# Masks of the self-attention's even heads moved from TensorE to VectorE, with new step tables for all engines

## The chip, the cores and the metric

One core of a Trainium2 chip runs the whole program, in one launch. The metric is the device time of that launch in microseconds (us). The engines are named as the profile names them: PE (TensorE, matmuls; PEld its weight loads), DVE (VectorE), ACT (ScalarE), POOL (GpSimd) and SP (SyncE, which issues the DMAs).

## The reference, cut to what matters

Four blocks in a row on x of 32 batch elements, each 256 x 256 (positions x channels), with a context of 120 x 256 per element.

```
x = L0(x, ctx)     # causal self-attention, cross-attention, feed-forward with gelu
x = L1(x, ctx, m)  # self-attention with the mask m, cross-attention, feed-forward with relu
x = L2(x, ctx, ctx, mask_b)   # cross-attention with a mask per element, 16 heads of 16
x = L3(x, ctx, ctx)           # cross-attention, 16 heads of 64
...
def _attention(q, k, v, mask):            # in L1, 16 heads of 16
    scores = einsum('bqhd,bkhd->bhqk', qh, kh) / sqrt(hd)
    if mask is not None:
        scores = where(mask != 0, finfo.min, scores)   # one 256 x 256 mask for all
    p = softmax(scores); out = einsum('bhqk,bkhd->bqhd', p, vh)
```

Behind each attention and feed-forward stands a residual sum with a layer norm.

## The kernel before, in words

The program makes three passes over the 32 elements: l0 and l1 are the first two blocks, l2 holds the last two. All matrices stay in SBUF during a pass; q, k and the maxima of the scores are split into bf16 parts that are stored to HBM ("spill") and loaded back in another layout ("stack").

What is done to one element in one pass is cut into steps, each named kind.key.number: `scores_exp.own.3` is the scores of the self-attention's fourth head (key "own"; "other" is the cross-attention in l0 and l1, "three" is L3's attention in l2). Every engine has a table of steps for each pass (`LISTS`, from line 56), written out by hand or by a planner: after the slash stands a number `at`, in units of one element's period. `Step` (line 298) makes it the place START + i + at of element i (`SPREAD` shifts some elements a little), and `run` sorts an engine's steps of all passes and elements by this place. So the steps of about four elements are interleaved on each engine. The numbers set the order alone: at run time an engine takes its steps in this order and waits only on semaphores, for the data of the step and for its buffers (classes `Count` and `Where`). A step that is ready early starts early, if the steps ahead of it on its engine are done.

The steps that matter here:

- **scores_exp** (PE line 1300, ACT line 742): scores of one head of 256 queries and keys, as two bf16 matmuls into one PSUM bank, keys on the partitions. Where `Att.on_pe(j)` is true a third matmul (line 1327) of the identity `identb` by `mask_less` adds -2^100 at masked places. ACT then takes the exponential (line 756) into one of 8 buffers of probabilities. In l2 a step holds two heads of 120 keys.
- **mask_probs** (DVE line 1025 and on, the operation in line 1038): where on_pe is false, the probabilities' minimum with a matrix that is 0 at masked places, in place in SBUF. In l1 before there is none. In l2 there are eight per element, against `m_cols`, the element's own mask, which the step mask.m makes (PE turns the mask, DVE copies it, line 952).
- **probs_v** (PE, helper `mm`, line 1140): probabilities by values, four heads a step; it waits for the exponentials of its heads and for their masks, where DVE makes them (semaphore masked_by_dve).
- **norm.3** (DVE line 927, two operations): the normalised x of the feed-forward in l1, and of L3 in l2; it releases **xb.3** on POOL (lines 615 and 619, two operations of 128 x 512: times gamma, plus beta). In l2 **xb.1**, two operations of the same form for L2's output, stands right behind it in POOL's queue.
- **negate_t** (PE line 1297): the turned maxima, once per element for "own".

A matmul in f32 is one row in the order and two records in the trace; one in bf16 is one of each. Below the tables, lines are three higher in the changed file.

```
class Att:
    def on_pe(self, j):
        return self.exp_on == "pe" or self.exp_on == "half" and j % 2 == 1
...
        for t in range(QT):
            ins = mm(bank[:, t * T:(t + 1) * T], ks[kq, at, t * P:(t + 1) * P], qs[kq, at, :], t == 0)
        if a.on_pe(j):
            ins = mm(bank[:, :], identb[:, :], mask_less[:, :, :].rearrange("p k t -> p (k t)"), False)
...
        p = probs[key][:, j % a.slots, :].rearrange("p (k t) -> p k t", k=QT)
        most = mask_cols[:, :, :]
    v.tensor_tensor(p, p, most, ALU.min).then_inc(masked_by_dve.sem, 1)
```

Of the kernel before, what the change touches and what calls it, by code (L numbers as in the profile page):

```python
# [46 lines left out]
START = {"l0": 0.0, "l1": 31.8284, "l2": 64.9766}  # L47

SPREAD = {
# [26 lines left out]
            ff_in.ff.3/3.5466 ff_in.ff.2/3.7171 ff_out.ff.0/3.8605 ff_out.ff.1/3.9361 ff_out.ff.2/3.9954 ff_out.ff.3/4.0581  # L76
        """,
# [28 lines left out]
            masks.l1.0/1.2  # L106
# [31 lines left out]
            scores_max.other.5/2.4297 scores_max.other.2/2.4340 scores_max.other.1/2.4383 scores_max.other.6/2.4426
            scores_max.other.0/2.4469 negate_t.other.0/2.5454 scores_exp.other.1/2.6252 scores_exp.other.6/2.6296
            scores_exp.other.7/2.6340 scores_exp.other.0/2.6383 scores_exp.other.4/2.6427 scores_exp.other.3/2.6558  # L140
            scores_exp.other.2/2.6946 scores_exp.other.5/2.7168 probs_v.other.2/2.7575 probs_v.other.0/2.7661
            probs_v.other.1/2.7747 probs_v.other.3/2.7833 heads_q.other.1/2.8282 heads_q.other.0/2.8369 heads_t.other.0/2.8988
            project_out.other.0/3.1065 norm.2.0/3.5477 ff_in.ff.0/3.5908 ff_in.ff.3/3.6601 ff_in.ff.1/3.7938 ff_in.ff.2/3.8456
            ff_out.ff.0/3.9163 ff_out.ff.1/4.0201 ff_out.ff.2/4.0633 ff_out.ff.3/4.1710
        """,
        "ACT": """
            turn.0.0/0.2824 project_k.own.0/0.5466 project_q.own.0/0.5962 scores_exp.own.1/1.2539 scores_exp.own.5/1.2634
            scores_exp.own.0/1.2729 scores_exp.own.6/1.2919 scores_exp.own.7/1.3014 scores_exp.own.2/1.3109
            scores_exp.own.3/1.3204 scores_exp.own.4/1.3320 scores_exp.own.8/1.3597 scores_exp.own.11/1.3692
            scores_exp.own.10/1.3787 scores_exp.own.14/1.3882 scores_exp.own.15/1.3977 scores_exp.own.9/1.4072  # L150
            scores_exp.own.12/1.4178 scores_exp.own.13/1.4351 probs_v.own.0/1.4446 probs_v.own.1/1.4929 context.c.0/1.5608
            heads_t.own.0/1.6644 project_k.other.0/1.8509 norm.1.0/1.8941 project_q.other.0/2.0080 scores_exp.other.1/2.6454
            scores_exp.other.4/2.6549 scores_exp.other.0/2.6739 scores_exp.other.7/2.6834 scores_exp.other.6/2.6929
            scores_exp.other.3/2.7024 scores_exp.other.5/2.7265 scores_exp.other.2/2.7360 probs_v.other.1/2.7973
            probs_v.other.0/2.8068 heads_t.other.0/2.9267 norm.2.0/3.5657 ff_in.ff.0/3.6306 ff_in.ff.3/3.7455 ff_in.ff.1/3.8336
            ff_in.ff.2/3.9119 weights.own_qkv.0/-0.2786 weights.own_o.0/0.6740 weights.other_qkv.0/1.2081
            weights.other_o.0/2.1299 weights.ff1.0/2.9487 weights.ff2.0/3.2897
        """,
        "DVE": """
            split_hi_k.own.0/0.5651 split_rest_k.own.0/0.5741 split_mid_k.own.0/0.5885 split_hi_q.own.0/0.6210  # L160
            split_rest_q.own.0/0.6345 split_mid_q.own.0/0.6489 scores_max.own.9/0.8999 scores_max.own.12/0.9151
            scores_max.own.5/0.9302 scores_max.own.6/0.9454 scores_max.own.11/0.9606 scores_max.own.7/0.9758
            scores_max.own.8/0.9910 scores_max.own.14/1.0062 scores_max.own.1/1.0214 scores_max.own.10/1.0366
            scores_max.own.13/1.0518 scores_max.own.0/1.0670 scores_max.own.3/1.0822 scores_max.own.15/1.0974
            scores_max.own.4/1.1125 scores_max.own.2/1.1277 negate.own.0/1.1497 negate.own.1/1.1540 negate.own.2/1.1585
            negate.own.3/1.1630 negate_t.own.0/1.1772 project_v.own.0/1.2958 heads_rec.own.1/1.5572 heads_rec.own.0/1.5953
            heads_q.own.0/1.5999 heads_q.own.1/1.6278 project_out.own.0/1.7610 stats.1.0/1.7753 norm.1.0/1.8260
            split_hi_k.other.0/1.8656 split_rest_k.other.0/1.8762 split_mid_k.other.0/1.8849 split_hi_q.other.0/2.1429
            split_rest_q.other.0/2.1651 split_mid_q.other.0/2.1814 project_v.other.0/2.2890 scores_max.other.7/2.4092
            scores_max.other.3/2.4221 scores_max.other.4/2.4334 scores_max.other.6/2.4523 scores_max.other.2/2.4635  # L170
            scores_max.other.1/2.4748 scores_max.other.5/2.4860 scores_max.other.0/2.5104 negate.other.0/2.5240
# [1266 lines left out]
def build(nc, ins, out):  # L1438
# [185 lines left out]
    mask_rows, mask_cols = t["mask_rows"], t["mask_cols"]  # L1624
# [105 lines left out]
```

## Time and profile before

| | us |
|---|---|
| median of 3 runs | 4811.43 (4810.87 to 4811.61) |
| the profiled execution, its own time | 4819.19 |
| its span in the trace | 4817.4 |
| PE busy | 4665.7 (97%) |
| DVE busy | 3353.2 (70%) |
| ACT busy | 2622.3 (54%) |
| POOL busy | 1369.9 (28%) |

The mean granted clock of TensorE was 0.99. The span is the stretch that the trace covers; the time is a little longer. A busy share over the whole span mixes three passes, so it should be read by stage. The stretches read by stage below hold ten elements of l1 and ten of l2, away from the seams at which one pass runs out while the next begins.

### The profile page before, as it was taken

What the parts mean: (1) busy time and instruction counts of PE and PEld (TensorE: products, weight loads), DVE (VectorE), ACT (ScalarE), POOL (GpSimd) and SP (SyncE); (2) the same over time, 40 slices, a digit from 0 to 9 for tenths busy, and PEclk for the clock granted to TensorE, in tenths of its full rate; (3) what the DMA queues carried; (4) which work ended last, traced back from release to release, by engine and by line L of the source; (5) the groups of instructions that cost most, each with busy time, mean ns of one, the idle gap of its engine ahead of it and who ended that gap; (6) DMA issues with size and microseconds to landing.
All of it is one profiled execution on the core that took longest, in us unless ns stands there. A gap on an engine that the chain in (4) does not pass through costs nothing. (4 is left out here: it accounts for less than half of the span.)

```text
span 4817.4 us, 101571 instructions
## 1 busy us (share of the span) xinstructions
PE 4665.7 (97%) x36479; PEld 3761.6 (78%) x36544; DVE 3353.2 (70%) x10821; ACT 2622.3 (54%) x6913; POOL 1369.9 (28%) x1813
## 2 busy tenths in 40 slices
PE   4999999999999999999999999989999999999998
PEld 3788888888887778878788787867777777777776
DVE  3677777777777766766667666656676766767674
ACT  1556656565665445454444544535565656565655
POOL 2343333333333123233332333322121212121212
PEclk8999999999999999999999999999999999999999
DMA  4444444444444344444444444432222222222211
GB/s 142 130 126 141 124 143 126 138 130 129 144 121 143 119 128 131 123 121 132 131 131 118 118 131 123 124 92 65 71 60 68 62 65 66 62 67 61 70 58 32
DMA packets 393288, 513.56 MB, mean 107 GB/s; under 512 B 109136, under 2 KB 360784, under 8 KB 371280
## 3 DMA queue, kind: packets, MB, share of 16 engines
q1 hardware_dynamic: 379008, 490.25, 34.6%
q10 hardware_dynamic: 13776, 16.81, 1.2%
q8 instruction: 290, 4.75, 0.4%
q14 instruction: 214, 1.75, 0.1%
HBM read 266.30 MB, written 236.72 MB: 104 GB/s over the span
## 5 line engine op out<-in xcount | busy, mean ns | idle before, releaser
L756 ACT ACTIVATE probs_own<-bank 128x384 f32<-128x384 f32 (+2 forms) x1280 | 607.3, 570 | 682.0 <-remote 361.2
L1140 PE MATMUL bank<-ht,w_ff 128*128 128x256 f32 x2048 | 493.3, 384 | 2.3 <-ACT ht L675 2.2
L1140 PE MATMUL bank<-w_ff,ffh 128*128 128x256 f32 x2048 | 489.3, 382 | 2.0 <-DVE ffh L1113 1.5
L574 POOL TENSOR_SCALAR veps<-meanvar 128x2 f32<-128x2 f32 x256 | 77.2, 302 | 1408.7 <-DVE meanvar L915 1408.2
L1022 DVE TENSOR_REDUCE nmf_other<-bank 128x4 f32<-128x480 f32 x512 | 311.1, 650 | 158.0 <-PE bank L1140 157.6
L1140 PEld LDWEIGHTS bank<-ht,w_ff 128*128 128x128 f32 x2048 | 372.6, 191 | 58.8 <-issue 12.8
L1140 PEld LDWEIGHTS bank<-w_ff,ffh 128*128 128x128 f32 x2048 | 374.6, 190 | 49.3 <-DVE ffh L1113 2.5
L1140 PE MATMUL bank<-qstack_own,kstack_own 99*128 99x256 bf16 (+2 forms) x2560 | 397.2, 266 | 15.4 <-DMA qstack_own<-nm_t_own 8.8
L1018 DVE CUSTOM_DVE_ANT_0 bank<-bank,mask_rows 128x256 f32<-128x256 f32 x1024 | 393.3, 463 | 13.0 <-PE bank L1140 13.0
L841 ACT ACTIVATE probs_other<-bank,negmax 128x120 f32<-128x120 f32 x1024 | 355.5, 375 | 43.9 <-DVE negmax L1120 43.9
L1140 PE MATMUL bank<-kstack_own,qstack_own 96*128 96x256 bf16 (+2 forms) x3072 | 353.7, 245 | 18.3 <-DMA qstack_own<-q_parts 16.1
L643 POOL TENSOR_TENSOR other_parts<-other_words,other_parts 128x240 bf16<-128x240 f32 (+1 forms) x128 | 114.5, 904 | 846.8 <-issue 418.1
L1140 PE MATMUL bank<-ht,w_own 128*128 128x256 f32 x1280 | 314.7, 389 | 24.1 <-ACT ht L675 24.1
L1140 PEld LDWEIGHTS bank<-qstack_own,kstack_own 99*128 99x128 bf16 (+1 forms) x2560 | 230.5, 106 | 118.2 <-DMA qstack_own<-nm_t_own 27.5
L1140 PEld LDWEIGHTS bank<-kstack_own,qstack_own 96*128 96x128 bf16 x3072 | 252.4, 98 | 89.0 <-issue 14.1
L756 ACT ACTIVATE probs_other<-bank 120x512 f32<-120x512 f32 x512 | 283.1, 611 | 57.3 <-PE bank L1140 54.2
L1140 PE MATMUL bank<-probs_own,v_aug_own 128*32 128x256 f32 (+2 forms) x5120 | 292.3, 364 | 6.9 <-POOL probs_own L629 1.6
L1018 DVE DVE_READ_ACCUMULATOR2_ANT nmf_own<- 128x1 f32 x2048 | 289.3, 141 | 0.0
L1140 PEld LDWEIGHTS bank<-ht,w_own 128*128 128x128 f32 x1280 | 232.9, 192 | 70.0 <-issue 42.9
L643 POOL TENSOR_TENSOR k_parts_own<-ot_raw_own,k_parts_own 128x512 bf16<-128x512 f32 (+1 forms) x96 | 96.0, 1000 | 652.7 <-DVE k_parts_own L975 652.7
L1120 DVE TENSOR_REDUCE negmax<-bank 128x4 f32<-128x480 f32 x256 | 155.8, 650 | 179.8 <-PE bank L1140 178.8
L1018 DVE CUSTOM_DVE_ANT_0 bank<-bank,m_rows 128x120 f32<-128x120 f32 x1024 | 247.7, 322 | 44.1 <-PE bank L1140 44.1
(172 smaller groups left out, 10899.1 us busy)
## 6 DMA issues: line engine op xcount, KB each, us to landing
qstack_own<-q_parts SPq DMA_DIRECT2D x96, 768.0 KB, 7.1
kstack_own<-k_parts SPq DMA_DIRECT2D x64, 768.0 KB, 5.5
qstack_other<-q_parts SPq DMA_DIRECT2D x64, 768.0 KB, 5.8
q_parts<-q_parts_own SPq DMA_DIRECT2D x96, 384.0 KB, 2.6
k_parts<-k_parts_own SPq DMA_DIRECT2D x64, 384.0 KB, 2.6
q_parts<-q_parts_own SPq DMA_DIRECT2D x96, 256.0 KB, 2.2
q_parts<-other_parts SPq DMA_DIRECT2D x64, 384.0 KB, 2.6
other_words<-k_parts SPq DMA_DIRECT2D x64, 360.0 KB, 3.4
```

The costliest lines, as they stand in the source:

```text
L574: nc.gpsimd.tensor_scalar(veps[key][:, :], meanvar[key][:, :, 1], r["norms"][key]["eps"], None, ALU.add).then_inc(veps_ready.sem, 1)
L643: nc.gpsimd.tensor_tensor(f3[2], x32, f3[1], ALU.subtract).then_inc(lo_ready.sem, 1)
L756: nc.scalar.activation(probs[key][0:rows, j % a.slots, 0:n], bank_of(u)[0:rows, 0:n], ACT.Exp, scale=a.scale).then_inc(a_done.sem, 1)
L841: ins = nc.scalar.activation(probs3[:, j % 4, n, :], bank[:, n * S2:(n + 1) * S2], ACT.Exp, scale=-1.0, bias=negmax3[:, j, n:n + 1], accum ...
L1018: ins = v.tensor_tensor_reduce(scores, scores, add, -1.0, LIMIT if a.masked == "each" else 3.0e38, ALU.add, ALU.min, nmf[key][:, t, at:at ...
L1022: ins = v.tensor_reduce(nmf[key][:, t, first:first + FT * len(heads) - FT + 1:FT], bank[:, 0:len(heads) * nk].rearrange("p (h k) -> p h k" ...
L1120: v.tensor_reduce(negmax3[:, j, :], bank_of(u)[:, 0:HG * S2].rearrange("p (h k) -> p h k", k=S2), AX_X, ALU.min).then_inc(negmax3_ready.se ...
L1140: return nc.tensor.matmul(out, lhsT, rhs, start=first, stop=True, skip_group_check=True)
```

## The change

One word makes `exp_on` of l1's self-attention "half". Odd heads keep the mask matmul; for even heads DVE gets eight steps mask_probs per element, on `mask_cols` (128 x 512, bf16). To make mask_cols with the right value for a query that has every key masked, the setup gets a second step masks.l1.1 (two small matmuls on PE, a maximum on DVE) and three more operations of masks.l1.0. START changes, SPREAD loses nearly all its entries, and the tables of l1 and l2 are written anew for PE, ACT, DVE, POOL and SP; those of l0 stay but for the masks steps. In POOL's tables of l2 the steps have the same order as before.

```diff
-START = {"l0": 0.0, "l1": 31.8284, "l2": 64.9766}
+START = {"l0": 0.0, "l1": 31.8, "l2": 64.8288}
 
 SPREAD = {
-    "l0": {1: (0.0007, 1.0001), 3: (-0.0041, 1.0), -4: (-0.0012, 1.0), -2: (0.0, 0.9969)},
...
+    "l0": {-2: (0.0, 0.9969)},
+    "l1": {},
+    "l2": {},
...
+            masks.l1.1/1.25
...
-            masks.l1.0/1.2
+            masks.l1.0/1.2 masks.l1.1/1.3
...
-            split_lo_k.own.0/0.2431 split_lo_q.own.0/0.3002 stats.1.0/1.1564 xb.1.0/1.9864 stats.3.0/2.7911 xb.3.0/2.9318
+            split_lo_k.own.0/0.4798 split_lo_q.own.0/0.5561 stats.1.0/1.3812 xb.1.0/2.2396 stats.3.0/3.0285 xb.3.0/3.1850
...
     own = Att("self", (w_own[:, 0], col["q_b"], "0"), (w_own[:, 1], col["k_b"], "0"), (w_own[:, 2], None, "0"), w_own[:, 3], spr["v_b"], "all",
-              "dve", "pe")
+              "dve", "half")
```

The steps of the setup that "half" adds, in `build` (they stood in the file before, but were skipped with "pe"):

```
    if own.exp_on != "pe":
        none_left = sb("none_left", [P, QT])
        make_masks[0] += [lambda v, bank: v.tensor_reduce(none_left[:, :], mask_rows[:, :, :], AX_X, ALU.max),
                          lambda v, bank: v.tensor_scalar(none_rows, none_left[:, :, None].broadcast_to((P, QT, P)), 0.0, None, ALU.is_lt),
                          lambda v, bank: v.tensor_scalar(mask_cols[:, :, :], mask_j, 0.0, 2.0, ALU.is_equal, ALU.mult)]
        make_masks[1] += [lambda v, bank: v.tensor_tensor(mask_cols[:, :, :], mask_cols[:, :, :],
                                                          bank[:, None, 0:T].broadcast_to((P, QT, T)), ALU.max)]
```

**First place: DVE in l1, around norm.3.** In the order before (BN_ rows are the statistics of the layer norms, xn_other the residual sum of the cross-attention):

```order
L914 BN_AGGR meanvar<-moments 128x2 [waits veps_ready,moments_half]
L915 BN_AGGR meanvar<-moments 128x2
L990 TENSOR_TENSOR other_words<-bank,vectors_l 120x16x16 [waits a_full]
L927 TENSOR_SCALAR xh<-xn_ff,meanvar,rstd 128x256 [waits rstd_ready,moments_ready]
L927 TENSOR_SCALAR xh<-xn_ff,meanvar,rstd 128x256
L907 BN_STATS moments<-xn_other 128x6
L908 BN_STATS moments<-xn_other 128x6
```

And with the change:

```order
L978 CAST other_parts<-other_words 128x240 [waits rest_ready]
L1104 TENSOR_TENSOR xn_other<-bank,xb 128x512 [waits xhat_ready,d_full]
L930 TENSOR_SCALAR xh<-xn_ff,meanvar,rstd 128x256 [waits rstd_ready,moments_ready]
L930 TENSOR_SCALAR xh<-xn_ff,meanvar,rstd 128x256
L1041 TENSOR_TENSOR probs_own<-probs_own,mask_cols 128x512 [waits a_done]
L1041 TENSOR_TENSOR probs_own<-probs_own,mask_cols 128x512
L1041 TENSOR_TENSOR probs_own<-probs_own,mask_cols 128x512 [waits a_done] x2
L910 BN_STATS moments<-xn_other 128x6 [waits d_done]
```

Before, the two operations of norm.3 (L927) had statistics behind them and there was no mask anywhere; now (L930) they stand directly ahead of the first four masks, and the second four come one short step later, behind the statistics. On POOL xb.3 is followed in l1 by the statistics of the next norm (before: by xb.1).

**Second place: DVE in l2, around norm.3.** In the order before:

```order
L987 COPY v_aug_own<-bank 120x16x16 [waits d_full]
L1130 TENSOR_TENSOR probs_other<-probs_other,rec 128x480 [waits recip3_ready]
L1038 TENSOR_TENSOR probs_own<-probs_own,m_cols 120x512 [waits a_done] x8
L927 TENSOR_SCALAR xh<-xn_ff,meanvar,rstd 128x256 [waits rstd_ready,moments_ready]
L927 TENSOR_SCALAR xh<-xn_ff,meanvar,rstd 128x256
L1120 TENSOR_REDUCE negmax<-bank 128x4 [waits a_full] x3
```

And with the change:

```order
L990 COPY v_aug_own<-bank 120x16x16
L955 TENSOR_SCALAR m_cols<-bank 120x256 [waits d_full]
L1128 RECIPROCAL rec<-den 128x4
L930 TENSOR_SCALAR xh<-xn_ff,meanvar,rstd 128x256 [waits rstd_ready,moments_ready]
L930 TENSOR_SCALAR xh<-xn_ff,meanvar,rstd 128x256
L1041 TENSOR_TENSOR probs_own<-probs_own,m_cols 120x512 [waits d_done,a_done]
L1041 TENSOR_TENSOR probs_own<-probs_own,m_cols 120x512 [waits a_done] x4
L1041 TENSOR_TENSOR probs_own<-probs_own,m_cols 120x512
```

norm.3 went from behind the eight masks to directly ahead of them, and the copy of the mask (L955), which stood early in the period, now comes two steps before norm.3. The queue's order of the masks is 0, 3, 4, 6, 5, 7, 1, 2, so the fifth is that of exponential 5, the second that probs_v.2 needs.

**Third place: PE in l2, from the mask's transpose to probs_v, with the change:**

```order
L1219 MATMUL bank<-identb,m_rows 120x128 [waits mask_ready,d_done]
L1219 MATMUL bank<-identb,m_rows 120x128
L1143 MATMUL bank<-qstack_own,kstack_own 120x256 [waits a_done,nm_rows_own]
...
L1143 MATMUL bank<-qstack_own,kstack_own 120x256 [waits d_done]
L1143 MATMUL bank<-qstack_own,kstack_own 120x256
L1143 MATMUL bank<-ct,ff_xu 128x120 [waits a_done]
L1143 MATMUL bank<-ct,ff_xu 128x120 x7
L1143 MATMUL bank<-vectors,probs_other 128x120 [waits a_done]
L1143 MATMUL bank<-vectors,probs_other 128x120 x7
L1143 MATMUL bank<-probs_own,v_aug_own 32x256 [waits a_done,masked_by_dve]
```

The eight scores_exp (16 matmuls with qstack_own) stand in one row between the transpose and project_k3.three.1 (ct, ff_xu); scores3.three.6 and .7 follow, then probs_v.own.2. In the order before, the transpose stood over half a period ahead of the scores.

## Rows read from the trace of the kernel before

**Rows 1.** The page, busy time, share of the span and instructions of each engine.
```profile
PE 4665.7 (97%) x36479; PEld 3761.6 (78%) x36544; DVE 3353.2 (70%) x10821; ACT 2622.3 (54%) x6913; POOL 1369.9 (28%) x1813
```
**Rows 2.** Busy us, l1 then l2: length, PE, PEld, DVE, ACT, POOL, PEclk.
```profile
2393.60:2898.50 504.90, 503.76 (x3882) 405.10 (x3902) 347.68 (x1261) 243.02 (x520) 156.55 (x170) 1.00 0.42 123
3777.70:4256.30 478.60, 473.67 (x3660) 372.98 (x3660) 336.42 (x1301) 292.57 (x991) 95.58 (x100) 1.00 0.22 64
```
**Rows 3.** Issues of line 1297, l1 and l2; min/median/max ns, first and last start.
```profile
L1297 PE MATMUL bank<-identb,nm_parts_own x24: 219/224/228, 2393.6 to 2949.0; 128*96 128x128 bf16 x24
L1297 PE MATMUL bank<-identb,nm_parts_own x22: 219/223/228, 3777.7 to 4256.4; 128*96 128x128 bf16 x22
```
**Rows 4.** Timeline of PE in l1: start, us, engine, line, operation.
```profile
2448.35 0.38 PE L1140 MATMUL bank<-mask_less,identb 128*128 128x512 bf16 x1
2448.56 0.38 PE L1140 MATMUL bank<-qstack_own,kstack_own 99*128 99x256 bf16 x2
2448.78 0.38 PE L1140 MATMUL bank<-mask_less,identb 128*128 128x512 bf16 x1
...
2452.60 1.93 PE L1140 MATMUL bank<-probs_own,v_aug_own 128*32 128x256 f32 x32
```
**Rows 5.** Timeline of DVE in l2.
```profile
3877.97 4.91 DVE L1038 TENSOR_TENSOR probs_own<-probs_own,m_cols 120x512 f32<-120x512 f32 x8
3882.79 0.73 DVE L927 TENSOR_SCALAR xh<-xn_ff,meanvar,rstd 128x256 f32<-128x256 f32 x2
```
**Rows 6.** Timeline of PE in l2.
```profile
3871.23 1.94 PE L1140 MATMUL bank<-ct,ff_xu 128*128 128x120 f32 x16
...
3879.42 1.16 PE L1140 MATMUL bank<-vectors,probs_other 64*128 64x120 f32 x16
...
3881.30 2.27 PE L1140 MATMUL bank<-probs_own,v_aug_own 120*32 120x256 f32 x32
```
**Rows 7.** Timeline of ACT in l2.
```profile
3877.34 3.06 ACT L756 ACTIVATE probs_own<-bank 120x512 f32<-120x512 f32 x6 [0.72 <-PE bank L1140]
```
**Rows 8.** Timeline of POOL in l2.
```profile
3883.69 1.28 POOL L615 TENSOR_TENSOR xb<-xh,vectors_l 128x512 f32<-128x512 f32 x1 [5.30 <-issue]
...
3887.62 1.28 POOL L619 TENSOR_TENSOR xb<-xb,vectors_l 128x512 f32<-128x512 f32 x1
```
**Rows 9.** Timelines of DVE and POOL in l1.
```profile
2398.85 0.73 DVE L927 TENSOR_SCALAR xh<-xn_ff,meanvar,rstd 128x256 f32<-128x256 f32 x2 [1.31 <-POOL rstd L580]
...
2399.75 1.27 POOL L615 TENSOR_TENSOR xb<-xh,vectors_l 128x512 f32<-128x512 f32 x1 [1.01 <-issue]
```
**Rows 10.** Timelines of DVE and POOL in l2, its first elements.
```profile
3317.74 2.27 DVE L1130 TENSOR_TENSOR probs_other<-probs_other,rec 128x480 f32<-128x480 f32 x2
3319.94 0.17 DVE L1125 RECIPROCAL rec<-den 128x4 f32<-128x4 f32 x1
...
3317.91 1.59 POOL L615 TENSOR_TENSOR xb<-xh,vectors_l 128x512 f32<-128x512 f32 x1 [1.82 <-issue]
3319.58 1.57 POOL L619 TENSOR_TENSOR xb<-xb,vectors_l 128x512 f32<-128x512 f32 x1
```
**Rows 11.** The mask's copy of l2; min/median/max ns, first and last start.
```profile
L952 DVE TENSOR_SCALAR m_cols<-bank x10: 283/284/285, 3804.9 to 4235.6; 120x256 bf16<-120x256 bf16 x10
```
**Rows 12.** Timeline of PE at the seam l1 to l2, and late in l2.
```profile
3172.21 0.42 PE L1297 MATMUL bank<-identb,nm_parts_other 128*96 128x128 bf16 x2 [1.93 <-DVE nm_parts_other L1057]
...
3174.60 3.76 PE L1140 MATMUL bank<-ht,w_ff 128*128 128x256 f32 x8 [1.11 <-ACT ht L675]
...
4766.28 1.89 PE L1140 MATMUL bank<-ht,qstack_other 128*128 128x256 f32 x8
```
**Rows 13.** Busy us in a stretch behind such a wait; the 0.50 is PEclk.
```profile
3175.00:3178.00 3.00, 3.00 (x8) 2.35 (x8) 0.00 (x0) 0.00 (x0) 0.00 (x0) 0.50 0.02 5
```
**Rows 14.** Timelines of DVE and PE near the start.
```profile
74.43 0.51 DVE L1633 TENSOR_SCALAR mask_less<-ffh 128x512 bf16<-128x512 int32 x1
...
75.26 0.86 PE L1140 MATMUL bank<-probs_own,v_aug_own 128*32 128x256 f32 x16 [1.35 <-POOL probs_own L629]
```

More of the change, by code:

```diff
@@ L141 @@
[L141 to L144, printed above, removed]
+            turn.0.0/0.2816 project_k.own.0/0.5115 project_q.own.0/0.6348 project_v.own.0/0.7564 scores_max.own.14/1.0038
@@ L148 @@
[L148 to L157, printed above, removed]
+            turn.0.0/0.2960 project_k.own.0/0.6403 project_q.own.0/0.6756 scores_exp.own.2/1.3751 scores_exp.own.5/1.3849
@@ L165 @@
[L165 to L169, printed above, removed]
@@ L186 @@
+            store.x.0/4.5154
         """,
@@ L200 @@
[L200 to L204 removed]
+            context.c.0/0.2471 project_k.own.0/0.4115 turn.0.0/0.4329 project_q.own.0/0.4627 project_v.own.0/0.7228
@@ new lines @@
+            probs_v.own.0/1.1641 probs_v.own.1/1.1769 heads_q.own.0/1.2067 heads_q.own.1/1.2159 heads_t.own.0/1.2516
+            project_v3.three.1/1.2609 project_out.own.0/1.2973 project_v3.three.0/1.3341 norm.1.0/1.4514
+            project_q3.three.0/1.5275 project_q3.three.1/1.5644 scores3.three.0/1.6032 scores3.three.1/1.6033
+            scores3.three.2/1.7029 scores3.three.3/1.7030 turn3.three.0/1.8380 project_q3.three.3/1.9360
+            project_q3.three.2/1.9771 turn3.three.1/2.0139 scores3.three.6/2.1234 scores3.three.7/2.1235 turn3.three.2/2.1881
@@ L213 @@
[L213 to L216 removed]
+            context.c.0/0.3764 project_k.own.0/0.4363 turn.0.0/0.4479 project_q.own.0/0.5052 project_k3.three.0/0.9417
@@ new lines @@
+            scores_exp.own.0/1.0562 scores_exp.own.3/1.0664 scores_exp.own.4/1.0765 scores_exp.own.6/1.0867
+            scores_exp.own.7/1.0968 scores_exp.own.5/1.1070 scores_exp.own.2/1.1171 scores_exp.own.1/1.1273 probs_v.own.1/1.1682
+            probs_v.own.0/1.1918 heads_t.own.0/1.2666 project_k3.three.1/1.4070 norm.1.0/1.4683 project_q3.three.0/1.5701
+            scores3.three.1/1.6575 project_q3.three.1/1.6860 scores3.three.0/1.7064 scores3.three.3/1.7424
+            scores3.three.2/1.7821 turn3.three.0/1.8530 project_q3.three.2/2.0197 project_q3.three.3/2.0299 turn3.three.1/2.0401
@@ new lines @@
+            mask_probs.own.0/1.0710 mask_probs.own.3/1.0837 mask_probs.own.4/1.0965 mask_probs.own.6/1.1092
+            mask_probs.own.5/1.1220 mask_probs.own.7/1.1348 mask_probs.own.1/1.1475 mask_probs.own.2/1.1603
+            heads_rec.own.0/1.2217 heads_q.own.0/1.2266 heads_rec.own.1/1.2337 heads_q.own.1/1.2386 project_out.own.0/1.3399
+            stats.1.0/1.3552 norm.1.0/1.4095 project_v3.three.0/1.4760 scores3.three.1/1.6268 scores3.three.0/1.6429
+            turn3_rec.three.1/1.6905 turn3.three.1/1.6949 scores3.three.3/1.7265 turn3_rec.three.0/1.7395
```

153 lines of the change are left out of this document (77 added, 76 removed), and 2 rows, old and new, of the table SPREAD.

## The prediction

> **What bounds the kernel now.** I read the page's busy times first: TensorE works 97% of the span [rows 1]. The busy time by stage, ten elements of each pass, shows that this is so inside every pass and not only on average: 503.76 of 504.90 us in l1, 473.67 of 478.60 in l2, at a granted clock of 1.00, with VectorE at 347.68 and 336.42 and GpSimd at 156.55 and 95.58 [rows 2]. So PE's queue sets the period of one element. One line issues two matmuls per element; their first and last starts, of 12 elements in l1 and 11 in l2, give the period: (2949.0 - 2393.6)/11 = 50.5 us in l1 and (4256.4 - 3777.7)/10 = 47.9 us in l2 [rows 3]. Two consequences: a matmul less is time gained as long as PE does not wait, and a wait of PE that comes back with each element costs 32 times its length, since there is 0.1 us (l1) to 0.5 us (l2) of idle time per element to take it up.
>
> The sum is made against the profiled execution's 4819.2 us; the runs shown have a median of 4811.4 us, 8 us less, so I put the changes on the median. A measurement tells 0.2%, some 10 us, from no change.
>
> **Term 1, matmuls removed.** In l1 each head's scores are two matmuls and the mask a third; they follow each other at 0.21 and 0.22 us [rows 4]. The change drops the third for even heads: 8 x 0.22 = 1.75 us per element, 56 us in 32 elements. They stand in one row of back-to-back work, so all of it is on the path. Gain bound: **-56 us**.
>
> **Term 2, masks on VectorE.** The same form of mask (f32 probabilities against bf16 mask, min) already runs in l2: eight in a row take 4.91 us, 0.61 each [rows 5]. In l1 that adds 8 x 0.61 = 4.9 us to 34.8 us of VectorE work in a 50.5 us period: there is room. What PE may feel is the latency before probs_v, which now waits for the masks also. In l2, where it always did, 32 probs_v matmuls take 2.27 us against 1.93 in l1 [rows 4, 6]: 0.33 us per element, if nothing else comes between. ACT's exps go at 0.5 us each [rows 7], as before.
>
> **Term 3, the new order, and whom the masks meet.** This is what I rest the forecast on. GpSimd's step xb (two 128x512 operations, 1.27 us each) is released by norm.3.0 of VectorE. Before, in l2 norm.3 stands behind the eight masks: masks 3877.97 to 3882.79, norm 3882.79, xb from 3883.69, four operations end to end, since xb.1 stands right behind xb.3 in GpSimd's queue [rows 5, 8]. In l1 norm.3 ended at 2399.6 and xb began at 2399.75, and VectorE had no masks there [rows 9]. In the new order norm.3.0 stands directly in front of the masks in both passes, while GpSimd's queue still has xb.3 as its next step (in l2 xb.1 behind it, whose awaited step, project_out3 of the element before, is past). Nothing holds xb back until the masks are done, so both run at once.
>
> What that costs, the trace shows where VectorE has two operations with two SBUF inputs while xb is issued: GpSimd's operation, issued at 3317.91, took 1.59 us and the second 1.57, not 1.27; the two VectorE operations took 2.27 us, not twice the 0.61 of the masks [rows 5, 10]. They took turns: the first of VectorE, then xb's first half, then the second of VectorE, then xb's second half. Each GpSimd operation that slips in makes what follows on VectorE 2.27 - 1.22 = 1.05 us late.
>
> The Trainium skill has a rule for this ("SBUF — State Buffer", section "Who interferes with whom"): a VectorE instruction with two SBUF inputs and a GpSimd one that reads SBUF want the same pair of ports, the first to start holds it for its whole instruction and the other stands still. It speaks against this change; taken by its letter a slip costs GpSimd's whole 1.27 us rather than 1.05, and the forecast would be some 27 us higher. The trace agrees on the turns and shows the smaller price.
>
> *l2.* PE's order from the mask transpose on: eight pairs of scores (8 x 0.22 = 1.8 us), project_k3 (16 matmul records, 1.9 us), two scores3 steps (16 short ones, 1.1 us, both [rows 6]), then probs_v.2: PE is there 4.8 us after the transpose. probs_v.2 needs the fifth mask of VectorE's queue. The first can begin after the copy of the mask (0.28 us [rows 11]), a reciprocal (0.17 [rows 10]) and norm.3.0 (0.73 [rows 5]), with the waits between them some 1.5 us after the transpose; the fifth would end 5 x 0.61 later, at 4.6 us: just in time. With four GpSimd operations between the five masks it ends 4 x 1.05 = 4.2 us later, and PE waits 4.2 us, with the rest of probs_v, turn3 and heads_q queued behind, and ACT's copy of the heads behind these. Bounds: 0 if GpSimd does not get in, 4 x 1.27 = 5.1. For 31 elements (the last has no follower): **+130 us** (0 to +158).
>
> *l1.* Here 13 scores steps stand before probs_v.0, six with a mask: 7 x 0.22 + 6 x 0.44 = 4.2 us, and probs_v.0 takes half of 1.93 us, so PE is at probs_v.1 after 5.1 us. The fourth mask, which that needs, would end at about 4.3 us (third exp at 1.8 us, then four masks), 0.8 before. Two GpSimd operations make it 2 x 1.05 = 2.1 us late: 1.3 us of waiting, with the 0.33 us of term 2 **1.6 us** per element, +51 us in 32 (bounds 0 and 2.5 + 0.33 us). With term 1 l1 comes to 51 - 56 = **-5 us**: what the masks give, xb takes. The second batch of four masks meets no GpSimd operation of that size.
>
> **Term 4, the clock after a wait.** After PE stood still for 1.93 us (and 1.11 more soon after), its next eight ff matmuls took 3.76 us; the same form took 1.89 at full speed [rows 12]. The granted clock was 0.50 there, so 1.2 GHz in place of 2.4 [rows 13]. In l2 the new wait of 4.2 us is longer, so I expect the same behind it: a loss of 3.76 - 1.89 = 1.9 us, of which probs_v hides some 0.5, since the last three masks pace it anyway: 1.4 us, 31 times **+43 us** (0 to +58). In l1 the wait falls in two parts, each below 1.93 us, the shortest that the rows show with a slow stretch behind it: I take 0 (bound 1.4 x 32 = +45).
>
> **Term 5, once only.** The setup of the mask for VectorE (a reduction, a comparison, the mask's columns, a maximum) follows on VectorE's queue on what ends at 74.94, and PE has two small matmuls for it just before the probs_v that begins at 75.26 [rows 14]: three more operations of 0.5 us before it, **+1.6 us** (0 to 2.4). The first, second and last elements of each pass move too: PE's idle time at the two seams and at the end can go either way; I take 0 and up to 10 us either way. DMA: SP's spills and loads move with the steps that they follow, none is added.
>
> **Sum:** 4811.4 - 5 + 130 + 43 + 1.6 = **4981 us**. Own range of this case: without term 4, 4938; with the whole 1.27 us per slip 28 us more, with the slow clock in l1 too 45 more: 4930 to 5050.
>
> **The rivals.**
> - *The masks hold their place; faster.* VectorE's next mask is always ready behind the last one, and it may keep GpSimd out until the row is done. For it: the trace has one case only of xb issued between two such operations. Against it: in that one case the second operation stood ready too, and GpSimd got in. Then only terms 1, 2 and 5 stand: 4811.4 - 56 + 10.6 + 1.6 = **4767 us**, 4755 if the 0.33 is hidden.
> - *It meets in l1 only; no change.* If xb.3 in l2 comes late (it also waits for the output's store), the masks are past: 4811.4 - 5 + 1.6 = **4808 us**.
> - *The slow clock takes l1 too; slower still.* From 1.93 us of waiting on, l1 pays 1.4 us more for each element: 4981 + 45 = **5026 us**.
> - *The mask matmuls are hidden already*, because PE waits for ACT's exps in that row: 16 exps at 0.5 us are 8 us against 16 x 0.44 = 7 us of scores. Then term 1 is nothing and only l1's waits are left: 4981 + 56 = **5037 us**. Against it: PE is busy 99.8% of that stage [rows 2].
>
> **How the numbers follow.** That the two engines meet follows from the order alone; that GpSimd gets in rests on one place in the trace. I give the forecast and its two slower kin (clock in l1, matmuls hidden) 0.74 together (0.60, 0.09 and 0.05), the masks that hold their place 0.21, the meeting in l1 only 0.05. Faster 0.21, same 0.05, slower 0.74. To hold 8 in 10 the range must reach from the faster rival's 4767 to 5035, above which some 0.06 is left, as is below. The likeliest case's own range is 4930 to 5050.
>
> **What would show it.** Right: xb's operations near 1.6 us and the masks' group at a mean near 1.2 us in l2; probs_v in l2 with about 4 us of idle time before it per element, ended by VectorE's masks; l2's period near 53.5 us, l1's near 50.4; a granted clock under 1.00 in l2. Wrong: masks still 0.61 us apart in l2 with xb running longer or later, l1's period near 49 us, l2's at 47.9.

## The result and the profile after

The changed kernel takes 5049.5 us (median of 4 runs, 5048.0 to 5054.6), the kernel before 4811.5: a ratio of 1.0492, 95% interval 1.0478 to 1.0507. It is slower by 238 us, where I had forecast slower by 170; the time lies 14 us above the range.

The page's busy line, against [rows 1]:

```profile
PE 4707.6 (93%) x36228; PEld 3806.1 (75%) x36292; DVE 3700.8 (73%) x11081; ACT 2640.4 (52%) x6913; POOL 1414.1 (28%) x1813
```

PE has 42 us more of busy time, but its share fell from 97% to 93%: some 190 us of the difference are new idle time. The same three readings as before the change, first the issues of line 1300 (1297 before; l1, then l2), to be held against [rows 3]:

```profile
L1300 PE MATMUL bank<-identb,nm_parts_own x18: 219/224/228, 2610.9 to 3020.0; 128*96 128x128 bf16 x18
L1300 PE MATMUL bank<-identb,nm_parts_own x20: 219/219/219, 3708.4 to 4200.0; 128*96 128x128 bf16 x20
```

Nine elements in l1 and ten in l2: (3020.0 - 2610.9)/8 = 51.1 us per element, 50.5 before, and (4200.0 - 3708.4)/9 = 54.6 us, 47.9 before. So l1 gained nothing (+0.6 us, some 20 us in 32 elements) and l2 lost 6.7 us per element, some 205 us in 31. The busy time by stage (8 elements of l1, 10 of l2, and one stretch behind a wait in l2; columns as in [rows 2], with PEclk behind POOL):

```profile
2610.90:3019.90 409.00, 394.11 (x3040) 318.50 (x3057) 327.24 (x1073) 196.20 (x417) 132.33 (x136) 1.00 0.42 122
3653.80:4199.90 546.10, 499.68 (x3661) 394.61 (x3661) 386.50 (x1301) 295.85 (x990) 100.43 (x100) 0.94 0.19 56
3829.70:3833.20 3.50, 3.50 (x32) 1.33 (x32) 3.46 (x6) 0.60 (x1) 0.00 (x0) 0.50 0.02 5
```

l1 has 15 us of idle PE in 8 elements at full clock. l2 has 46 us in 10, and its mean granted clock is 0.94. The third line says when it is lower: 0.50 right behind a wait. What PE waits for in l1, us in total, times and the longest:

```profile
PE bank L1143 <- ACT probs_own L759: 9.7, 8, 1.2
PE bank L1143 <- DVE probs_own L1041: 3.6, 8, 0.8
```

And in l2:

```profile
PE bank L1143 <- DVE probs_own L1041: 36.3, 10, 3.8
PE bank L1143 <- DMA qstack_own<-nm_t_own: 10.1, 10, 1.2
```

A wait for ACT's exponentials in l1 is the profile's guess; the timelines show which it was. In l2, VectorE, GpSimd and PE at the same masks as in [rows 5, 8]:

```profile
3821.30 0.73 DVE L930 TENSOR_SCALAR xh<-xn_ff,meanvar,rstd 128x256 f32<-128x256 f32 x2 [0.66 <-POOL rstd L583]
3822.27 9.19 DVE L1041 TENSOR_TENSOR probs_own<-probs_own,m_cols 120x512 f32<-120x512 f32 x8 [0.23 <-ACT probs_own L759]
...
3822.21 1.27 POOL L618 TENSOR_TENSOR xb<-xh,vectors_l 128x512 f32<-128x512 f32 x1 [1.01 <-issue]
3823.56 1.60 POOL L622 TENSOR_TENSOR xb<-xb,vectors_l 128x512 f32<-128x512 f32 x1
3825.12 1.71 POOL L618 TENSOR_TENSOR xb<-xh,vectors_l 128x512 f32<-128x512 f32 x1
3826.91 1.59 POOL L622 TENSOR_TENSOR xb<-xb,vectors_l 128x512 f32<-128x512 f32 x1
...
3821.17 1.96 PE L1143 MATMUL bank<-qstack_own,kstack_own 99*120 99x256 bf16 x16 [0.94 <-DMA qstack_own<-nm_t_own]
...
3829.70 3.64 PE L1143 MATMUL bank<-probs_own,v_aug_own 120*32 120x256 f32 x32 [3.71 <-DVE probs_own L1041]
```

norm.3 ends at 3822.0, xb starts at 3822.21, the masks at 3822.27. Eight masks take 9.19 us in place of 4.91, and three of xb's four operations 1.6 to 1.7 us in place of 1.27. (The first one got in before the first mask.) They take turns: each mask that meets an operation of xb starts some 1.68 us before the next mask, the last ones 0.61 us, and (9.19 - 4.91)/4 = 1.07 us per GpSimd operation. The fifth mask ends at 3829.65, and probs_v starts at 3829.70. PE, done with project_k3 and scores3 by 3826.0, waits 3.71 us, and its 32 probs_v matmuls then take 3.64 us, 2.27 before [rows 6]. A second wait is new, 0.94 us before the scores, for the DMA that brings the turned maxima.

In l1 the same picture, VectorE's first four masks, xb.3, and the two halves of probs_v:

```profile
2616.64 4.65 DVE L1041 TENSOR_TENSOR probs_own<-probs_own,mask_cols 128x512 f32<-128x512 f32 x4
...
2616.89 1.56 POOL L618 TENSOR_TENSOR xb<-xh,vectors_l 128x512 f32<-128x512 f32 x1 [0.64 <-issue]
2618.53 1.61 POOL L622 TENSOR_TENSOR xb<-xb,vectors_l 128x512 f32<-128x512 f32 x1
...
2619.15 1.07 PE L1143 MATMUL bank<-probs_own,v_aug_own 128*32 128x256 f32 x16 [0.31 <-DVE probs_own L1041]
2621.44 1.07 PE L1143 MATMUL bank<-probs_own,v_aug_own 128*32 128x256 f32 x16 [1.22 <-ACT probs_own L759]
```

Four masks take 4.65 us where four of [rows 5] would take 2.45: 1.1 us per operation of xb. The second half of probs_v begins at 2621.44, right behind the last of these masks, which ends at 2621.29; the eight exponentials that it needs are done by 2618.97. So the 1.22 us that the profile gives to ACT belong to the masks as well.

### The profile page after: what moved, and what is told of

Its sections match the earlier page's. It is cut to its first block and busy times, and to the rows that moved or that the text cites. A ratio compares the mean times of both kernels' runs of the same rounds, so it can differ in the third digit from the quotient of the medians.

```text
span 5046.2 us, 101409 instructions
## 1 busy us (share of the span) xinstructions
PE 4707.6 (93%) x36228; PEld 3806.1 (75%) x36292; DVE 3700.8 (73%) x11081; ACT 2640.4 (52%) x6913; POOL 1414.1 (28%) x1813
## 5 line engine op out<-in xcount | busy, mean ns | idle before, releaser
L1143 PE MATMUL bank<-probs_own,v_aug_own 128*32 128x256 f32 (+2 forms) x5120 | 341.7, 410 | 158.1 <-DVE probs_own L1041 122.7
L1143 PE MATMUL bank<-qstack_own,kstack_own 99*128 99x256 bf16 (+2 forms) x2560 | 352.0, 267 | 50.7 <-DMA qstack_own<-nm_t_own 46.6
L1143 PEld LDWEIGHTS bank<-probs_own,v_aug_own 128*32 128x32 f32 (+1 forms) x5120 | 160.9, 119 | 295.0 <-DVE probs_own L1041 133.5
L646 POOL TENSOR_TENSOR other_parts<-other_words,other_parts 128x512 bf16<-128x512 f32 (+1 forms) x128 | 114.4, 903 | 826.9 <-issue 500.1
L675 ACT ACTIVATE ot_raw_own<-bank 128x512 f32<-128x512 f32 (+1 forms) x256 | 144.6, 578 | 331.2 <-PE bank L1143 331.2
L1021 DVE DVE_READ_ACCUMULATOR2_ANT nmf_own<- 128x1 f32 x2048 | 310.8, 152 | 0.0
L1041 DVE TENSOR_TENSOR probs_own<-probs_own,m_cols 120x512 f32<-120x512 f32 x256 | 283.5, 1174 | 16.5 <-ACT probs_own L759 16.4
```

Of the source, the lines that this page charges most:

```text
L646: nc.gpsimd.tensor_tensor(f3[2], x32, f3[1], ALU.subtract).then_inc(lo_ready.sem, 1)
L675: return nc.scalar.activation(out, in_, ACT.Copy, scale=scale)
L1021: ins = v.tensor_tensor_reduce(scores, scores, add, -1.0, LIMIT if a.masked == "each" else 3.0e38, ALU.add, ALU.min, nmf[key][:, t, at:at ...
L1143: return nc.tensor.matmul(out, lhsT, rhs, start=first, stop=True, skip_group_check=True)
```

## The experiments

Each kernel is the changed one with the edit shown, if nothing else is said. Runs 1 to 4 and 10 are single runs, beside which the kernel before took 4806.9 us (10: 4811.0), so a difference to the changed kernel's 5049 us is uncertain by some 5 us. Theory: xb on GpSimd and the masks on VectorE take turns, and the rest follows from that. Its rivals: other parts of the new order make the passes longer; the masks pace what follows, not the clock.

**1. norm.3 behind the masks, in l2 alone**

```diff
-project_out3.three.0/2.9872 stats.3.0/3.0026 norm.3.0/3.0568
+project_out3.three.0/2.9872 stats.3.0/3.0026 norm.3.0/3.1720
```

> In l2 alone norm.3 goes behind the eight masks again, as it stood before the change; all else is the changed kernel. If xb on GpSimd taking turns with the masks is the cause of the loss in l2: the masks are 0.6 us apart again, PE's wait of 3.6 us per element before probs_v and the slow clock behind it go, the period of l2 falls from 54.6 to 48.5 to 49 us (the wait of 1 us for the turned maxima's DMA may stay), and the time from 5049 to 4860 to 4875 us. If another part of the new order of l2 makes it long (the late copy of the mask, the place of the scores, probs_v one step too early): the period stays above 53 us and the time above 5000 us.

Measured: 4857.3 us. The issues of line 1300 in l2, then the timelines of VectorE (its last six masks and norm.3), GpSimd and PE:

```profile
L1300 PE MATMUL bank<-identb,nm_parts_own x24: 219/219/219, 3717.1 to 4248.7; 128*96 128x128 bf16 x24
```

```profile
3819.65 3.73 DVE L1041 TENSOR_TENSOR probs_own<-probs_own,m_cols 120x512 f32<-120x512 f32 x6
3823.30 0.73 DVE L930 TENSOR_SCALAR xh<-xn_ff,meanvar,rstd 128x256 f32<-128x256 f32 x2
...
3824.20 1.53 POOL L618 TENSOR_TENSOR xb<-xh,vectors_l 128x512 f32<-128x512 f32 x1 [6.96 <-issue]
...
3822.09 1.98 PE L1143 MATMUL bank<-probs_own,v_aug_own 120*32 120x256 f32 x32
```

(4248.7 - 3717.1)/11 = 48.3 us. Six masks in 3.73 us, 0.62 each, xb only behind norm.3, and no idle time before probs_v, which takes 1.98 us. One step moved by a tenth of a period takes back 192 of the 238 us. (The move also takes norm.3's own 0.73 us from ahead of the masks; run 3 prices xb alone.) The one wait of PE that the trace still shows in this stage is that for the DMA, 1.0 us per element; the period is 0.4 us above the old 47.9.

**2. norm.3 behind the first four masks, in l1 alone**

```diff
-norm.3.0/4.3960
+norm.3.0/4.4584
```

> In l1 alone norm.3 goes behind the first four masks; l2 is left as in the changed kernel. If xb between the masks is what keeps l1 from its gain: PE's two waits before probs_v (0.4 and 1.2 us per element) go, the period of l1 falls from 51.1 to about 49.3 us, and the time from 5049 to about 4990 us. If PE waits for the exponentials there (the profile puts 1.2 us to ACT), or xb late makes another wait: the period stays above 50.5 us and the time above 5030 us.

Measured: 4996.6 us, 53 us less than the changed kernel. The issues of line 1300 in l1:

```profile
L1300 PE MATMUL bank<-identb,nm_parts_own x18: 219/223/228, 2636.9 to 3032.8; 128*96 128x128 bf16 x18
```

And GpSimd's second operation of xb, then both probs_v of one element in PE's timeline:

```profile
2647.05 1.60 POOL L622 TENSOR_TENSOR xb<-xb,vectors_l 128x512 f32<-128x512 f32 x1
...
2644.60 1.93 PE L1143 MATMUL bank<-probs_own,v_aug_own 128*32 128x256 f32 x32
...
2649.39 2.23 PE L1143 MATMUL bank<-probs_own,v_aug_own 128*32 128x256 f32 x32
```

(3032.8 - 2636.9)/8 = 49.5 us; the first two steps of probs_v run in 1.93 us with no idle time before them. So both waits there were xb's, the one that the profile put down to ACT also. But 49.5 is only 1.0 us below the old 50.5: the matmuls removed should have given 1.75. Part of the rest is xb again: norm.3 now stands just ahead of the second four masks, xb's second operation takes 1.60 us beside them, and the second row of probs_v takes 2.23 us in place of 1.93, some 0.3 us per element and so in the other elements too. Runs 5 and 9 have the same place for norm.3 and the same 2.2 us.

**3. Two of the four long GpSimd operations taken away, in l2**

```diff
+few = 8 if u.of == 2 and key == "1" else C
-nc.gpsimd.tensor_tensor(xb[key][:, :, :], xh[src][:, :, :], mul[:, None, :].broadcast_to((P, QT, C)),
+nc.gpsimd.tensor_tensor(xb[key][:, :, 0:few], xh[src][:, :, 0:few], mul[:, None, 0:few].broadcast_to((P, QT, few)),
```

and so in the second operation.

> In l2 the two operations of xb.1 on GpSimd do 8 of the 256 columns of each half only (the rest of L2's scaled output is left out), so two of the four long operations that meet the masks are left. If each long operation makes the masks 1.05 us late: PE's wait before probs_v falls from 3.6 to about 1.5 us, and the period from 54.6 to between 50 us (if the clock stays high after the shorter wait) and 52.5 us (if it falls all the same); the time to between 4905 and 4985 us. If the masks are late for another reason than GpSimd's work: the period stays above 54 us.

Measured: 4920.1 us. The issues in l2:

```profile
L1301 PE MATMUL bank<-identb,nm_parts_own x22: 219/219/219, 3733.5 to 4239.2; 128*96 128x128 bf16 x22
```

PE's wait for the masks in 500 us, ten elements:

```profile
PE bank L1144 <- DVE probs_own L1042: 15.3, 10, 1.6
```

One probs_v in PE's timeline:

```profile
3845.38 2.45 PE L1144 MATMUL bank<-probs_own,v_aug_own 120*32 120x256 f32 x32 [1.50 <-DVE probs_own L1042]
```

(4239.2 - 3733.5)/10 = 50.6 us; the wait is 1.5 us per element where it was 3.6: 2.1 us less for two operations, 1.05 each, the price that the forecast used. Behind this shorter wait probs_v takes 2.45 us, not 3.64, at a granted clock of 1.00: the mean of these 500 us is 0.99, which is why the period is at the low end of what was expected.

**4. Work for PE in the wait, in l2**

```diff
-for m in range(n):
+for m in list(range(n)) * (3 if kind == "project_k3" and j == 1 else 1):
```

> The changed kernel with the eight matmuls of project_k3's second step in l2 done three times over, so that PE works 3.7 us more just where it waits for the masks. If the slow clock after that wait is a cost of its own: the clock stays at 1.00, probs_v and the turns behind it take 2.2 us and less instead of 3.6, the period of l2 falls from 54.6 to about 52 us though PE does more, and the time to about 4965 us. If what follows the wait is paced by the masks and not by the clock: the period stays within 0.5 us of 54.6 and the time within 20 us of 5049.

Measured: 4986.7 us. The issues in l2:

```profile
L1300 PE MATMUL bank<-identb,nm_parts_own x22: 219/219/219, 3700.7 to 4223.5; 128*96 128x128 bf16 x22
```

The tripled project_k3 and probs_v in PE's timeline:

```profile
3862.97 5.52 PE L1143 MATMUL bank<-ct,ff_xu 128*128 128x120 f32 x48
...
3869.67 2.44 PE L1143 MATMUL bank<-probs_own,v_aug_own 120*32 120x256 f32 x32
```

The busy time of 500 us of l2, with PEclk 1.00:

```profile
3700.00:4200.00 500.00, 488.87 (x3811) 392.57 (x3810) 370.94 (x1220) 282.63 (x948) 98.53 (x99) 1.00 0.20 57
```

PE does 3.6 us more per element (5.52 us for 1.94) and the period falls from 54.6 to (4223.5 - 3700.7)/10 = 52.3 us; probs_v takes 2.44 us, not 3.64. The fill stands in the place of the wait: the eight masks take 9.14 us, and probs_v begins 9.78 us after the mask's transpose, 9.74 in the changed kernel. So the 2.3 us are the slow clock's alone. Over 31 elements that is 71 us of l2's loss, and the wait itself some 115 us. (The time fell by 63 us only, in a single run; the elements without a wait pay for the fill too.)

**5. Both repairs**

The edits of 1 and 2 together.

> norm.3 goes behind the masks in both passes, so that xb meets no mask; the rest of the new order stays. If the two losses are separate and each as large as in its own run (192 us in l2, 53 us in l1): 5049 - 192 - 53 = 4804 us, with l1 at 49.5 and l2 at 48.3 us per element. If one repair moves a wait to the other pass or to the seam: above 4820 us.

Measured in three rounds: 4813.3 us, ratio to the kernel before 1.0005 (0.9995 to 1.0015). The issues in l1 and in l2:

```profile
L1300 PE MATMUL bank<-identb,nm_parts_own x18: 219/223/228, 2640.1 to 3037.0; 128*96 128x128 bf16 x18
L1300 PE MATMUL bank<-identb,nm_parts_own x22: 219/219/219, 3720.7 to 4203.9; 128*96 128x128 bf16 x22
```

49.6 and 48.3 us, as in the single runs; 9 us more than the sum of the two says. With both repairs, the change is worth nothing: what l1 gains (0.9 us per element, 29 us) goes in l2 (0.4 us, 13 us) and at the seams. At the fifth element of l1 this run is 9.5 us behind the kernel before (line 1300's issue at 1797.2 us, 1787.7 before), though near the end of l0 it is 8.7 us ahead (1412.5 us, 1421.2 before): 18 us go at the seam from l0 to l1 between these two traces. The expectation's "xb meets no mask" holds in l2 only; in l1 xb meets the second four masks, as in run 2.

**6. Scores3 ahead of the scores, to cover the wait for the DMA**

The edits of 5, and in l2:

```diff
-scores3.three.6/2.1234 scores3.three.7/2.1235
+scores3.three.6/2.0400 scores3.three.7/2.0401
```

> As the run with norm.3 behind the masks in both passes, and in l2 the two steps scores3 6 and 7 (1.1 us of matmuls) move from behind the scores to ahead of them, where PE waits 1.0 us per element for the DMA of the turned maxima. If that wait is a loss of its own, which came with the new order: it goes, the period of l2 falls from 48.3 to 47.3 us or a little more, and the time from 4804 to about 4775 us, below the kernel before. If the 1.1 us were needed behind the scores to give the masks time: PE waits for the masks instead, the period stays at 48.3 us.

Measured in three rounds: 4833.5 us, ratio 1.0043 (1.0027 to 1.0059): a miss, 20 us slower than run 5. The issues in l2:

```profile
L1300 PE MATMUL bank<-identb,nm_parts_own x22: 219/219/219, 3725.8 to 4215.8; 128*96 128x128 bf16 x22
```

Scores3 (vectors, probs_other) and probs_v in PE's timeline:

```profile
3826.99 1.16 PE L1143 MATMUL bank<-vectors,probs_other 64*128 64x120 f32 x16 [0.63 <-ACT probs_other L675]
...
3832.37 2.45 PE L1143 MATMUL bank<-probs_own,v_aug_own 120*32 120x256 f32 x32 [0.15 <-DVE probs_own L1041]
```

The wait for the DMA is gone. In its place PE waits 0.63 us for ACT's copy that scores3 reads, and probs_v takes 2.45 us, 1.98 in run 1: the masks pace it now, since the 1.1 us that covered them are gone. (Each of its four parts begins 0.05 us after a mask ends: 3832.32, 3832.92, 3833.52 and 3834.12.) Before that, the scores take 0.3 us longer. The period is (4215.8 - 3725.8)/10 = 49.0 us.

**7. The even heads' mask matmuls left out of the kernel before**

```diff
 def on_pe(self, j):
-    return self.exp_on == "pe" or self.exp_on == "half" and j % 2 == 1
+    return self.exp_on == "pe" and (self.masked != "all" or j % 2 == 1) or self.exp_on == "half" and j % 2 == 1
```

> The kernel before, in its own order, with the mask matmuls of l1's even heads left out and nothing in their place (those heads are not masked). If each matmul is worth its 0.22 us on the path: the period of l1 falls from 50.5 to 48.7 us and the time by 56 us, and what l1 lacks of that in the new order (49.5 us without xb between the masks) is lost in other places of the new order. If the exponentials or something else near them pace this row: the period falls by 1.0 us or less, and the time by 32 us or less.

Measured (one round): 4789.1 us, ratio 0.9952 (0.9935 to 0.9968), so 24 us and not 56. The issues in l1:

```profile
L1297 PE MATMUL bank<-identb,nm_parts_own x22: 219/223/228, 2425.7 to 2924.3; 128*96 128x128 bf16 x22
```

The timelines of PE, at the first scores and at probs_v, and of ACT between them:

```profile
2429.33 0.38 PE L1140 MATMUL bank<-qstack_own,kstack_own 99*128 99x256 bf16 x2
...
2434.05 1.93 PE L1140 MATMUL bank<-probs_own,v_aug_own 128*32 128x256 f32 x32 [1.05 <-ACT probs_own L756]
...
2429.97 1.57 ACT L756 ACTIVATE probs_own<-bank 128x512 f32<-128x512 f32 x3 [11.52 <-PE bank L1140]
2431.42 0.62 ACT L672 ACTIVATE ht<-bank 128x512 f32<-128x512 f32 x1
2431.90 2.59 ACT L756 ACTIVATE probs_own<-bank 128x512 f32<-128x512 f32 x5
```

(2924.3 - 2425.7)/10 = 49.9 us: 0.6 of the 1.75 us. From the first scores (2429.33) to probs_v (2434.05) PE needs 4.7 us, about as long as with the mask matmuls (2447.69 to 2452.60 in the trace of before), and 1.05 us of it is a new wait for ACT: eight exponentials at 0.5 us and a copy of 0.62 us between them set that stretch. The six mask matmuls left out ahead of probs_v, 1.3 us, had mostly filled a wait.

**8. The old order with the masks on VectorE**

The kernel before with "half", the setup steps, and in l1's tables

```diff
+mask_probs.own.0/1.2830 mask_probs.own.6/1.3020 mask_probs.own.2/1.3212 mask_probs.own.4/1.3425
+mask_probs.own.8/1.3700 mask_probs.own.10/1.3890 mask_probs.own.14/1.3985 mask_probs.own.12/1.4280
-norm.3.0/4.2759
+norm.3.0/4.4285
-xb.1.0/2.3437 ... xb.3.0/4.2926
+xb.1.0/2.4960 ... xb.3.0/4.4450
```

> The kernel before in its old order, with the masks of l1's even heads on VectorE: eight steps mask_probs set into its old table right behind their exponentials, and norm.3, xb.3 and xb.1 of l1 moved behind the last of them, so that they don't meet. If the new order was what cost the time, and the move of the masks itself is worth what the run without even masks showed: the period of l1 falls from 50.5 to 49.9 us or, with the masks' latency before probs_v, to some 50.2, l2 stays at 47.9, and the time is 4790 to 4805 us, below the kernel before. If the masks on VectorE cost PE more waiting than the 0.65 us per element that their matmuls held up: l1 at 50.5 us or above and the time at 4811 us or above.

Measured in three rounds: 4966.7 us, ratio 1.0325 (1.0309 to 1.0340), a miss by far. The issues in l1:

```profile
L1300 PE MATMUL bank<-identb,nm_parts_own x18: 219/223/228, 2617.8 to 3059.9; 128*96 128x128 bf16 x18
```

What PE waits for in 400 us of l1:

```profile
PE bank L1143 <- DVE probs_own L1041: 16.5, 7, 2.6
PE bank L1300 <- DVE nm_parts_other L1060: 10.3, 7, 1.5
PE bank L1143 <- DVE nmf_other L1025: 9.9, 7, 1.5
```

(3059.9 - 2617.8)/8 = 55.3 us. In the old order PE has 11 scores steps and then both halves of probs_v; with masks behind the exponentials it waits 2.6 us for them. VectorE's queue, held by masks that wait for exponentials (25.6 us in these 400 us), is then late for the maxima of the next attention (1.5 us) and their parts (1.5 us). So with the masks put there the old order of l1 is worse than the new one; other places for them in the old order weren't tried. Against runs 1, 2 and 5, the place of norm.3 is what cost the time, not the new order of l1 as a whole.

**9. The new order of l1, the old order of l2**

The tables of l1 of run 2, the tables of l2 of the kernel before, START of l2 at 65.08; SPREAD stays that of the changed kernel.

> The new order of l1 with norm.3 behind the first four masks, and the old order of l2 (with a later START for l2, 65.08). If the new order of l2 is worth nothing apart from the collision: l1 at 49.6 us, l2 at 47.9 us in place of 48.3, 13 us less than the run with both repairs, so some 4800 us if the seam costs no more. If the seam of the two orders costs more: 4810 to 4840 us, with both periods as said.

Measured in three rounds: 4795.0 us, ratio to the kernel before 0.9969 (0.9956 to 0.9981): 0.3% below it, small but with the whole interval under 1. The issues in l1 and in l2:

```profile
L1300 PE MATMUL bank<-identb,nm_parts_own x18: 219/223/228, 2641.3 to 3037.2; 128*96 128x128 bf16 x18
L1300 PE MATMUL bank<-identb,nm_parts_own x24: 219/223/228, 3712.4 to 4239.3; 128*96 128x128 bf16 x24
```

49.5 and 47.9 us, as expected, and by the ratios 0.36% below run 5.

**10. One SBUF input in place of two**

```diff
+if a.masked == "each":
+    v.tensor_scalar(p, p, 2.0, None, ALU.min).then_inc(masked_by_dve.sem, 1)
```

> The changed kernel with its order, but VectorE's eight mask operations of l2 take the minimum with the number 2 in place of the mask (the mask of l2 is left out): the same 120 x 512 in SBUF, one input from SBUF in place of two. xb on GpSimd is issued at the same time as before. If VectorE and GpSimd take turns because VectorE reads two inputs from SBUF: the masks are about 0.6 us apart or less, xb's operations take 1.27 us, the period of l2 falls from 54.6 to about 48.3 us and the time to about 4857 us. If any operation of VectorE on SBUF takes turns with GpSimd: the masks stay 1.1 us or more apart on average, and the period above 52 us.

Measured: 4949.4 us, between the two. The mask operations of l2 (min/median/max ns, first and last start):

```profile
L1042 DVE TENSOR_SCALAR probs_own<-probs_own x75: 411/415/1547, 3699.8 to 4160.5; 120x512 f32<-120x512 f32 x75
```

The timelines of one row of eight, of one operation of xb beside it, and of probs_v:

```profile
3846.64 7.04 DVE L1042 TENSOR_SCALAR probs_own<-probs_own 120x512 f32<-120x512 f32 x8 [0.25 <-ACT probs_own L759]
...
3849.20 1.45 POOL L618 TENSOR_TENSOR xb<-xh,vectors_l 128x512 f32<-128x512 f32 x1
...
3852.73 3.50 PE L1146 MATMUL bank<-probs_own,v_aug_own 120*32 120x256 f32 x32 [2.36 <-DVE probs_own L1042]
```

The first theory is refuted: an operation with one input takes 415 ns (684 with two) and still stands still beside xb, 1547 ns from start to end at most; eight take 7.04 us. The second theory's figures were missed as well: 0.88 us apart on average, and a period under 52 us. xb suffers less (1.45 us). PE waits 2.36 us, and behind that probs_v takes 3.50 us, at a granted clock of 0.54. The period is (4201.2 - 3739.6)/9 = 51.3 us.

## Why the prediction was right in kind and wrong in size

Two terms of the sum failed, the first in its mechanism, the fourth in its size; the third, on which I rested the forecast, held.

- **Term 1, matmuls removed, -56 us: the step that failed in its mechanism.** "They stand in one row of back-to-back work, so all of it is on the path." PE was busy there because the mask matmuls filled a stretch whose length ACT's exponentials set. Run 7 gives 24 us for all 256 matmuls in the old order. My fourth rival said this, in the form that everything is hidden; I gave it 0.05 and dismissed it with PE's busy share, which cannot show it: a busy engine may be filling a wait that it would have otherwise. In the new order they are worth some 1.0 us per element (51.1 us less 1.66 us of waits for the masks, against 50.5), some 32 us; why not 1.75 there isn't shown, for run 2 has no wait for ACT.
- **Term 2, the latency of the masks, 0.33 us:** it was counted within term 3's l1. In run 2 the first row of probs_v shows none of it; the second row takes 0.3 us more, but there xb stands between the masks, so no run shows a latency by itself.
- **Term 3, the collision: right, place and price.** Forecast 1.05 us per GpSimd operation, measured 1.07 in the timeline of l2, 1.1 in l1 and 1.05 in run 3. PE's wait in l2 was 3.6 to 3.7 us, forecast 4.2 (the forecast's own figures, the fifth mask at 4.6 + 4.2 us and PE at 4.8, make it 4.0); both the masks and PE came about a microsecond later than I had them. In l1 the waits were 1.66 us per element, forecast 1.6. Run 2 puts l1's part at 53 us, forecast 51.
- The Trainium skill ("SBUF — State Buffer", "Who interferes with whom") says that whoever is first holds the ports for a whole instruction and the other stands still. The trace agrees with the turns; the price is that of my row, 1.05 to 1.1 us, not the whole 1.27. The same section names VectorE's operations in a two-port performance mode, beside those with two SBUF inputs, as the kind that takes the ports. Run 10's one-input operation, 415 ns against 684 and in turns all the same, fits that, though no run shows the mode itself; I had read only the half on two inputs into its expectation.
- **Term 4, the clock: right in kind, its size the second step that failed.** Forecast 1.4 us per element, measured 2.3 (run 4), 71 us in place of 43. I took the loss of eight ff matmuls, less 0.5 us hidden by the masks, as the whole of it; the rows of after show the clock at 0.50 through all of probs_v (3.64 us, 2.44 in run 4) and on into the turns behind (8 turns take 1.75 us from start to start, 0.93 in run 4). With the wait 15 us shorter than forecast (115 for 130 us), l2's collision came to 192 us for 173.
- **Term 5, seams and setup:** forecast 1.6 us and up to 10 either way. The two periods account for some 230 of the 238 us, so in the changed kernel some 8 us are left for the seams; in run 5 one seam alone is 18 us, against a trace of the kernel before that is 8 us longer than its median.
- **Not seen: a wait that the new order of l2 brings by itself.** I followed PE from the mask's transpose on and took the scores to be ready. PE waits there 0.9 to 1.0 us for the DMA of the turned maxima (0.04 us in the trace of before, by the waits of ten elements); the period of l2 without the collision is 0.4 us longer, 13 us.
- **The 68 us by which the sum missed:** term 1 some 24, l2's collision 19 (the clock 28 more, the wait 15 less, the rest not told apart), the DMA 13, the seams and what the runs don't separate the remaining 12. That 5049 lies just inside the likeliest case's own range (4930 to 5050) is luck: the range reached so far by the whole 1.27 us per slip and by a slow clock in l1, and the traces show neither (the clock in l1 is 1.00).
- **The rivals.** "The masks hold their place" is refuted by every timeline of the collision. "It meets in l1 only" too. Even where the masks were made to hold their place (run 5, but for l1's second four), the time was 4813 and not 4767 us: the forecast's best case was 46 us too good, some 17 in l1, 13 in l2 and the rest at the seams. (Its 4755 should be 4757, and by the whole 1.27 us per slip l1 would add some 14 us to the 27.)

What stays open: why the matmuls removed give 1.0 and not 1.75 us per element in the new order, and which steps of the new order of l1 lose the time at the seam from l0 to l1.

## What to carry to other kernels

Where VectorE works on SBUF in a row that somebody waits for, look up what GpSimd has next in its queue and what releases it: an order that holds only because a planner's numbers say so does not hold a ready step back. And before a matmul is counted as a gain, take it out of the old kernel and put nothing in its place: PE's busy share does not tell work on the path from work that fills another engine's time.

## What the runs showed that I had not expected

- With VectorE's next mask ready each time, GpSimd still got in behind every single one until xb was done, and VectorE behind every GpSimd operation: strict turns, 1.05 to 1.1 us each, in the rows of l1 and l2 shown, and in run 10 with one input too.
- Whether the slow clock followed went with the wait before it: behind 3.71 us and 2.36 us of idle PE the granted clock was 0.50 and 0.54 and the 32 probs_v matmuls took 3.64 and 3.50 us; behind 1.50 us it was 1.00, and they took 2.45. So the last part of a wait can cost more than its length: run 3's 2.1 us less of waiting brought 4.0 us per element.
- An order that looks harmless can be far from it: run 8, with the same work as the changed kernel, is 155 us slower than the kernel before, and in l1 all of PE's waits there are for VectorE.
